# Causal attention over 2,048 positions: query chunks as the outer loop, heads inside

### What is the reference?

```python
Q = (hidden_states @ Wq.T).reshape(b, t, h, d)              # h = 16, d = 8
latent_k = hidden_states @ Wk_down.T                        # l = 64
latent_v = hidden_states @ Wv_down.T
q_lat = jnp.einsum('bthd,hdl->bthl', Q, q_to_latent)
logits = jnp.einsum('bthl,bsl->bhts', q_lat, latent_k) / math.sqrt(l)
logits = jnp.where(causal[None, None], logits, jnp.float32(-1e+30))
attn = jax.nn.softmax(logits, axis=-1)
ctx_lat = jnp.einsum('bhts,bsl->bhtl', attn, latent_v)
heads = jnp.einsum('bhtl,hld->bthd', ctx_lat, v_up)
out = heads.reshape(b, t, h * d) @ Wout.T
x = _layernorm(x + out)
x_mat, w_mat = fp8(x).astype(f16), fp8(weight).astype(f16)
x = _layernorm(x + (x_mat @ w_mat.T + bias))
```

### What was edited?

The outer loop goes over the four chunks of 512 queries, the inner one over the 16 heads; a unit is one head in one chunk (4, 8, 12 or 16 tiles of 128 keys). All loops are unrolled and share one numbering of slots, one slot a score tile. The keys of all heads stay in SBUF; a unit loads its own 512 columns of keys and queries. The maxima of four query blocks are turned by VectorE in 32x32 squares and loaded in four transfers per unit, without TensorE and ScalarE. Score tiles for the maxima use four adjoining banks, and one VectorE instruction reduces two of them. Values are multiplied per batch of four key tiles, in operations of 128 columns. The sums of three heads are copied, spread over their rows by a matmul, inverted, multiplied on GpSimd, and moved into `heads_t` by four transfers, in place of turns on TensorE. The projections, and the ends of chunks 0 to 2, share the three banks of the score tiles inside the loop; the end of chunk 3 follows it.

```diff
-    GROUPS = [[j] for j in range(2 * BC)] + [[8, 9], [10, 11], [12, 13, 14, 15]]
-    UNROLL = 3
-    S_RING, T_RING, P_RING = 3, 3, 3
-    EARLY = 19
...
+    UNITS = [(c, h) for c in range(NC) for h in range(H)]
+    NU = len(UNITS)
+    SIZE = [BC * (c + 1) for c, h in UNITS]
+    F = [sum(SIZE[:u]) for u in range(NU + 1)]
+    NT = F[NU]
+    UNIT_OF = [u for u in range(NU) for _ in range(SIZE[u])]
+    BATCH = BC
...
+    S_RING, T_RING, Q_RING, P_RING, M_RING = 4, 3, 8, 16, 4
+    LEAD = (16, 20, 24, 28)
+    LAG = 6
...
+    PV_AT = {BATCH * n + BATCH - 1 + LAG: n for n in range(NT // BATCH)}
...
+    ATTEND_AT = {SUMS_AT[6 * c + 5] + 14: c for c in range(NC - 1)}
...
+            def load_unit(u):
+                c, h = UNITS[u]
+                s = u % Q_RING
+                sp.wait_ge(q_stored[c], 16 * PARTS)
+                sp.wait_ge(ones_ready, c + 1)
+                if u >= Q_RING:
+                    sp.wait_ge(t_ready, F[u - Q_RING + 1])
+                k_rows = k_dram[h, :, :, tiles_of(c)].rearrange("d j t -> (d j) t").rearrange("(o r) t -> o r t", o=1)
+                sp.dma_start(k_aug[0:ROWS, h, tiles_of(c)],
+                             k_rows.broadcast_to([PARTS, PARTS * D, CW])).then_inc(unit_loaded[s], 16)
+                q_rows = q_dram[h, :, :, tiles_of(c)].rearrange("i d t -> (i d) t").rearrange("(r o) t -> r o t", o=1)
+                sp.dma_start(q_aug[0:ROWS, s, :],
+                             q_rows.broadcast_to([PARTS * D, PARTS, CW])).then_inc(unit_loaded[s], 16)
...
+            def load_max(u):
+                s, m = u % Q_RING, u % M_RING
+                sp.wait_ge(max_turned, u + 1)
+                if u >= Q_RING:
+                    sp.wait_ge(t_ready, F[u - Q_RING + 1])
+                to = q_aug[ROWS:MAXED, s, :].rearrange("p (r g a) -> p r g a", r=BC, a=VW)
+                for g in range(4):
+                    sp.dma_start(to[:, :, g, :], max_rows[g * VW:g * VW + PARTS * BC, m, :]).then_inc(max_loaded[s], 16)
...
+            def move_heads(n):
+                c, t = TRIPLETS[n]
+                rows = (3 if t < 5 else 1) * D
+                sp.wait_ge(normalised, n + 1)
+                if c >= 2:
+                    sp.wait_ge(attn_ready, c - 1)
+                for q in range(BC):
+                    sp.dma_start(heads_t[t * 3 * D:t * 3 * D + rows, c % 2, q * BT:(q + 1) * BT],
+                                 normal[q * VW:q * VW + rows, n % 2, :]).then_inc(heads_moved[n % 2], 16)
...
+            for u in range(Q_RING):
+                load_unit(u)
+            sp.dma_start(wout_sb[:], woutT).then_inc(tail_loaded, 16)
+            sp.dma_start(bias_sb[:], ffn_bias.rearrange("(o e) -> o e", o=1).broadcast_to([BT, E])).then_inc(tail_loaded, 16)
+            sp.dma_start(x_sb[:], x.rearrange("(b p) e -> p b e", p=BT)).then_inc(tail_loaded, 16)
+            for g in SLOTS:
+                for u in range(NU):
+                    if S_LAST_AT[u] + 4 == g:
+                        load_max(u)
+                if g - 7 in PROJECT_AT:
+                    store_parts(PROJECT_AT[g - 7])
+                if g in MOVE_AT:
+                    move_heads(MOVE_AT[g])
+                for u in range(NU - Q_RING):
+                    if F[u + 1] + 1 == g:
+                        load_unit(u + Q_RING)
...
+            def mask_unit(u):
+                base = (F[u + 1] - BC) % P_RING * CW
+                d = probs[:, base:base + BC * (CW + BT)].rearrange("p (r a) -> p r a", a=CW + BT)[:, :, 0:BT]
+                pool.wait_ge(t_exped, F[u + 1])
+                pool.affine_select(out=d, in_=d, compare_op=ALU.is_ge, fill=0.0, base=0,
+                                   pattern=[[0, BC], [1, BT]], channel_multiplier=-1).then_inc(masked, 1)
...
+            def max_tile(i):
+                u = UNIT_OF[i]
+                c, h = UNITS[u]
+                k = i - F[u]
+                if k == 0:
+                    pe.wait_ge(unit_loaded[u % Q_RING], UNIT_LOAD * (u // Q_RING + 1))
+                if i >= S_RING:
+                    pe.wait_ge(s_reduced, REDUCED[i - S_RING])
+                cc, r = k // BC, k % BC
+                w = CW if cc < c else (r + 1) * BT
+                keys = k_aug[0:ROWS, h, cc * CW:cc * CW + w]
+                for m in range(0, BT, COL):
+                    mm = pe.matmul(s_bank[i % S_RING][m:m + COL, 0:w], q_aug[0:ROWS, u % Q_RING, r * BT + m:r * BT + m + COL],
+                                   keys, start=True, stop=True)
+                mm.then_inc(s_ready, 1)
...
+            def score_tile(g):
+                u = UNIT_OF[g]
+                c, h = UNITS[u]
+                j = g - F[u]
+                if j == 0:
+                    pe.wait_ge(max_loaded[u % Q_RING], MAX_LOAD * (u // Q_RING + 1))
+                o = max(j - BC * c, 0) * BT
+                bank = claim(BANK_T[g])
+                for m in range(0, BT, COL):
+                    mm = pe.matmul(bank[m:m + COL, o:CW], k_aug[0:MAXED, h, j * BT + m:j * BT + m + COL],
+                                   q_aug[0:MAXED, u % Q_RING, o:CW], start=True, stop=True)
+                mm.then_inc(t_ready, 1)
...
+            def value_batch(n):
+                u = UNIT_OF[n * BATCH]
+                c, h = UNITS[u]
+                first, last = n * BATCH == F[u], (n + 1) * BATCH == F[u + 1]
+                if first:
+                    pe.wait_ge(v_ready, u + 1)
+                    if h % 3 == 0:
+                        pe.wait_ge(sums_copied, c * 6 + h // 3)
+                pe.wait_ge(t_exped, (n + 1) * BATCH)
+                if last:
+                    pe.wait_ge(masked, u + 1)
+                for g in range(n * BATCH, (n + 1) * BATCH):
+                    j = g - F[u]
+                    for q in range(max(j - BC * c, 0), BC):
+                        p = g % P_RING * CW + q * BT
+                        mm = pe.matmul(o_bank[q * VW:(q + 1) * VW, 0:BT], v_head[:, v_slot(h), j, :], probs[:, p:p + BT],
+                                       start=j == 0 and h % 3 == 0,
+                                       stop=j == BC * c + q and (h % 3 == 2 or h == H - 1))
+                mm.then_inc(p_used, 1)
...
+            def spread_sums(n):
+                bank = claim(BANK_SPREAD[n])
+                pe.wait_ge(sums_copied, n + 1)
+                pe.matmul(bank[:, 0:BT], spread[:, 1 if TRIPLETS[n][1] == 5 else 0, :], sums[:, n % 2, :],
+                          start=True, stop=True).then_inc(sums_spread, 1)
...
+            pe.wait_ge(preset, 6)
             pe.wait_ge(tail_loaded, 64)
+            for g in SLOTS:
+                if 0 <= g < NT:
+                    score_tile(g)
+                if g in PROJECT_AT:
+                    project(PROJECT_AT[g])
+                if g in VALUES_AT:
+                    project_values(VALUES_AT[g])
+                if g in SPREAD_AT:
+                    spread_sums(SPREAD_AT[g])
...
+                for i in range(S_UP_TO[g - 1], S_UP_TO[g]):
+                    max_tile(i)
+                if g in PV_AT:
+                    value_batch(PV_AT[g])
+            attend(NC - 1)
+            turn_y(NC - 1)
+            linear(NC - 1)
...
+            def reduce_pair(i):
+                u = UNIT_OF[i]
+                k = i - F[u]
+                cc, r, b = k // BC, k % BC, i % S_RING
+                scores = s_all[:, b * CW:(b + 2) * CW].rearrange("p (a t) -> p a t", a=2)
+                dve.wait_ge(s_ready, i + 2)
+                dve.tensor_reduce(tile_max[:, u % M_RING, r:r + 2, cc], scores, AX.X, ALU.max).then_inc(s_reduced, 1)
...
+            def turn_max(u):
+                m = u % M_RING
+                dve.wait_ge(max_split, 4 * (u + 1))
+                if u >= M_RING:
+                    w = u - M_RING
+                    dve.wait_ge(max_loaded[w % Q_RING], MAX_LOAD * (w // Q_RING + 1))
+                dve.transpose(max_rows[:, m, :], max_parts[:, m, :]).then_inc(max_turned, 1)
```

More of the change, by code:

```diff
@@ new lines, in postln_block_kernel @@
+    ENDING = 40
+    for g in range(NT, NT + ENDING):
+        S_UP_TO[g] = NT
+    SLOTS = range(START, NT + ENDING)
+    S_LAST_AT = [min(g for g in SLOTS if S_UP_TO[g] >= F[u + 1]) for u in range(NU)]
+    TURN_AFTER = [min(NT, F[u + 1] + 4) - 1 for u in range(NU)]
+    REDUCED = []
+    for u, (c, h) in enumerate(UNITS):
+        for k in range(SIZE[u]):
+            REDUCED.append((REDUCED[F[u] - 1] if u else 0) + (k // 2 + 1 if k < BC * c else 2 * c + k - BC * c + 1))
+    PV_AT = {BATCH * n + BATCH - 1 + LAG: n for n in range(NT // BATCH)}
@@ new lines, in postln_block_kernel @@
+    SUMS_AT = [F[u + 1] - 1 + LAG for u in LAST_UNIT]
+    COPY_SUMS_AT = {g + 1: n for n, g in enumerate(SUMS_AT)}
+    SPREAD_AT = {g + 3: n for n, g in enumerate(SUMS_AT)}
+    INVERT_AT = {g + 4: n for n, g in enumerate(SUMS_AT)}
+    NORMALISE_AT = {g + 5: n for n, g in enumerate(SUMS_AT)}
+    MOVE_AT = {g + 6: n for n, g in enumerate(SUMS_AT)}
+    PROJECT_AT = {}
```

(237 more changed lines are left out.)

792 lines of the change are left out of this document (206 added, 586 removed).

### What does the profiler show before the change?

The page is one execution under the profiler, slowest core; times in us unless marked ns, Lnnn a source line. Parts: engine busy times, 40 slices in busy tenths (PEclk is TensorE's granted clock), DMA queues, the critical chain, the costliest instruction groups (busy, mean ns, idle before and its releaser), DMA issues.

```text
span 513.5 us, 10370 instructions
## 1 busy us (share of the span) xinstructions
PE 478.3 (93%) x3488; PEld 188.2 (37%) x3488; DVE 400.3 (78%) x1060; ACT 340.0 (66%) x737; POOL 113.2 (22%) x374
## 2 busy tenths in 40 slices
PE   5589999999999999999999999999999999988950
PEld 2343334343424342433333343434343424335630
DVE  4789888888888888888888788888888888833466
ACT  3500676767667667676776677677667766777796
POOL 8020121211212121212121222212131212131141
PEclk9775799999999999999999999999999999999975
DMA  4543010101010101010010101010101010000003
GB/s 125 177 136 97 1 47 3 47 2 47 2 46 1 46 1 44 3 32 15 7 40 6 40 1 46 1 46 1 46 2 46 2 48 2 1 2 1 3 1 82
DMA packets 10810, 16.63 MB, mean 32 GB/s; under 512 B 1729, under 2 KB 7809, under 8 KB 10785
## 3 DMA queue, kind: packets, MB, share of 16 engines
q1 hardware_dynamic: 10417, 15.08, 9.5%
q0 software_dynamic: 368, 1.25, 1.0%
HBM read 11.93 MB, written 4.19 MB: 31 GB/s over the span
## 4 chain that ended last, share of the span: by engine, by line
PE 87%; DVE 4%; ACT 4%; DMA 2%; issue 1%; SPq 1%; ACTq 0%; DVEq 0%
PE o_bank L674 30%; PE t_bank L648 28%; PE s_bank L636 23%; DVE tile_max L879 2%; PE s_bank L759 1%; ACT y L552 1%; PE t_bank L612 1%; ACT probs L477 1%; PE misc L683 1%; DVE masked_scores L876 1%; PE o_bank L759 1%; DVE rest L854 1%; DMA xT_sb<-in_xT 1%; ACT z L552 1%; PE misc L690 1%
## 5 line engine op out<-in xcount | busy, mean ns | idle before, releaser
L477 ACT ACTIVATE probs<-t_bank 128x512 f32<-128x512 f32 (+3 forms) x640 | 299.5, 536 | 126.5 <-PE t_bank L648 123.2
L879 DVE TENSOR_REDUCE tile_max<-s_bank 128x1 f32<-128x512 f32 x384 | 251.3, 686 | 36.0 <-PE s_bank L636 33.5
L636 PE MATMUL s_bank<-k_aug,q_aug 96*128 96x512 bf16 (+3 forms) x640 | 226.5, 363 | 8.8 <-DMA q_aug<-q_parts_dram 6.5
L648 PE MATMUL t_bank<-q_aug,k_aug 128*128 128x512 bf16 (+3 forms) x640 | 215.9, 353 | 3.9 <-ACT probs L477 3.5
L674 PE MATMUL o_bank<-probs,v_head 128*32 128x128 f32 (+3 forms) x1740 | 163.4, 425 | 0.0
L876 DVE CUSTOM_DVE_ANT_0 masked_scores<-s_bank,mask 128x128 f32<-128x128 f32 (+3 forms) x256 | 122.1, 486 | 34.9 <-PE s_bank L636 34.9
L395 POOL TENSOR_SCALAR_AFFINE_SELECT probs<-probs 128x128 f32<-128x128 f32 x256 | 73.4, 294 | 304.7 <-ACT probs L477 302.1
L648 PEld LDWEIGHTS t_bank<-q_aug,k_aug 128*128 128x128 bf16 x640 | 60.6, 98 | 160.3 <-ACT probs L477 90.7
L636 PEld LDWEIGHTS s_bank<-k_aug,q_aug 96*128 96x128 bf16 x640 | 63.3, 99 | 71.9 <-DVE tile_max L876 17.1
L674 PEld LDWEIGHTS o_bank<-probs,v_head 128*32 128x32 f32 x1740 | 44.7, 108 | 52.4 <-ACT probs L477 27.3
L876 DVE DVE_READ_ACCUMULATOR2_ANT tile_max<- 128x1 f32 x256 | 21.5, 84 | 0.0
(11 more groups left out here) (120 smaller groups left out, 177.3 us busy)
## 6 DMA issues: line engine op xcount, KB each, us to landing
k_aug<-k_parts_dram SPq DMA_DIRECT2D x15, 288.0 KB
q_aug<-q_parts_dram SPq DMA_DIRECT2D x45, 96.0 KB
q_parts_dram<-q_parts SPq DMA_DIRECT2D x4, 384.0 KB, 2.9
k_parts_dram<-k_parts SPq DMA_DIRECT2D x4, 384.0 KB, 3.2
xT_sb<-in_xT SPq DMA_DIRECT2D x4, 256.0 KB, 4.8
x_sb<-in_x POOLq DMA_DIRECT2D x1, 1024.0 KB, 8.5
out<-z SPq DMA_DIRECT2D x4, 256.0 KB, 2.5
k_aug<-k_parts_dram SPq DMA_DIRECT2D x4, 72.0 KB
```

What stands on the lines that cost most here:

```text
L477: act.activation(probs[:, (b * NG + n) % P_RING, col + o:col + CW], t_bank[(b * NT + u) % T_RING][:, o:CW], ACT.Exp).then_inc(t_exped[b], 1)
L636: pe.matmul(bank[:, 0:w], q_aug[0:PAD, b, i * BT:(i + 1) * BT], k_aug[0:PAD, b, c * CW:c * CW + w], start=True, stop=True).then_inc(s_read ...
L648: pe.matmul(t_bank[(b * NT + u) % T_RING][:, o:CW], k_aug[:, b, j * BT:(j + 1) * BT], q_aug[:, b, c * CW + o:(c + 1) * CW], start=True, st ...
L879: ins = dve.tensor_reduce(top, scores, AX.X, ALU.max)
```

### How fast was the old version?

| | before |
|---|---|
| time, median of 3 runs | 513.78 us (513.67 to 514.24) |
| span of the profiled execution | 513.5 us |
| PE, busy share of the span | 478.3 us, 93% |
| DVE | 400.3 us, 78% |
| ACT | 340.0 us, 66% |
| POOL | 113.2 us, 22% |
| DMA | 16.63 MB, 32 GB/s over the span |
| chain of work that ended last | PE 87%, DVE 4%, ACT 4%, DMA 2% |

### What was expected?

The prediction took the queue that issues transfers as the new limit, its loss falling in chunk 0. 513.8 us - 24 (values) + 20 (work in the loop) + 24 (issues) + 5 (start) - 3 (tail) gave about 536 us, range 503 to 557.

### Faster or slower?

Change in run time: +25.9%.

The changed kernel takes 648.3 us (median of 4 runs, 643.4 to 650.5) against 513.8 us: 1.259 times as long, with a 95% interval of 1.254 to 1.264. The profiled execution took 643.4 us, with a span of 641.6 us.

A forecast was written before the change was run, and what follows sets the result against it.

The forecast's parts named there:

- the price of small issues: SyncE's queue: small issues estimated at 0.45 us, 7.3 issues or 3.9 us a unit; chunk 0 takes 62 us, 24 lost.
- the claim that chunks 1 to 3 hide them: Chunks 1 to 3: units have more work than the 3.9 us of issuing and hide it, so no loss there.
- the cost of the work put into the loop: Loop: sums, projections and ends put into it give about 20 us of TensorE's time back.
- the saving in the values: Values in operations of 128 columns instead of up to 512: 25.5 us a head, 1.5 us saved each, 24 us.
- Start and end: Scores begin near 46 us against 52, one head's maxima not done: 5 us lost; tail has one chunk's ends: 3 us less.
- the 5 us put down for maxima not yet done by then: Start of the loop: scores begin without one head's maxima done, 5 us lost.
- The way to 500 us: Small transfers issue in a third of the time, chunk 0 at VectorE's pace, ends fit score gaps: about 500 us; faster 0.27.

### Why was the prediction wrong?

The prediction was 536 us, between 503 and 557, on the ground that issuing transfers would be the new limit in chunk 0 (the first 512 queries) and that values in smaller operations would save 24 us. The direction and the named limit were right, the size was not: 648.3 us. Four steps fell short: the price of small issues, the claim that chunks 1 to 3 hide them, the cost of the work put into the loop, and the saving in the values. By the numbers below they come to about 29, 28, 40 and 18 us of the 112 us missing (an estimate; they overlap a little in chunk 0).

The main cause of the measured time is the way of the row maxima: four small transfers per unit (one head in one chunk) through SyncE's one queue, at 0.70 us an issue, which the scores wait for. With these transfers left out the kernel took 574.8 us, 73.5 us less. The other cause is the sums of the heads, the projections and the ends of chunks, which were put into the loop and share the three banks of the score tiles: with the spreading of the sums gone as well the kernel took 560.7 us, and with projections and ends gone too 514.5 us. These 60.3 us and the 73.5 us together come to the 134 us lost. What is left, scores, maxima, values and one end, takes as long as the whole kernel before did, though that one also did the projections, the sums and all four ends; so the bare loop is no faster.

- **Issues of small transfers: mis-sized.** They were put at 0.45 us, somewhat over half of a load's. They took 0.70 us (median of 256) for 0.8 KB, a load of 72 KB 0.71 to 0.82 us: the cost of an issue differs little between the two. The moves of heads are 1.5 per unit (96 for 64 units), not 1.3. The unit cost 5.8 us of issuing instead of 3.9, and chunk 0 took 90.9 us instead of the 62 forecast. That the issues bound it was tested three ways: with the maxima's transfers left out chunk 0 took 51.7 us, with one transfer per unit instead of four 62.8 us (the kernel 587.4), and with the loads issued by ScalarE's queue and four pieces as before 69.5 us (the kernel 613.4). The Trainium skill, in "Perfetto Trace Analysis", section What "DMA-bound" means, says that a kernel can be bound on the issuing engine's sequencer, whose track is then solid DMA slices. The trace agrees: SyncE's issues fill 79 of chunk 0's 91 us while the DMA engines' share is 0.10 to 0.15. The Trainium skill's "DMA: Bandwidth & Descriptors", section Issuing engines are not separate DMA queues, calls the issue time that several engines save usually small beside the transfer itself. Here one issue took 0.70 us, and a piece of maxima landed 1.7 us after its issue began; moving the loads to another queue gave 35 us.

- **"Chunks 1 to 3 have more work than that and hide it": the step that failed outright.** It compared rates, but the maxima also have a way to go after they are turned. The first piece starts up to 1.7 us after the turn (4.3 us in the first unit of chunk 1), three pieces take 2.2 us, and the last one has landed 1.7 to 2.2 us after its issue began: 3.9 to 6.1 us in most units. When they were turned, most units had six score tiles ahead of them, about 4 us at TensorE's full pace (an estimate: a unit of 12 tiles takes 8.1 us). TensorE waited for maxima 11.5 us in chunk 1, 6.5 in chunk 2 and 0.3 in chunk 3, so only the last chunk nearly hid them. Without the maxima's transfers chunks 1 to 3 took 101.5, 151.1 and 196.2 us instead of 118.2, 157.2 and 201.0, 28 us in all. With the maxima taken 8 tiles earlier there, they gained 23 us.

- **The starved stage also ran at a lower clock: not in the prediction.** In chunk 0 the granted clock was 0.71 and 0.59, a mean of stretches at 2.4 and at 1.2 GHz, in which TensorE waited for maxima again and again; in the run without their transfers it was 1.00 from 60 to 98 us. A diagonal batch of values took 1.87 us at 142 us, where a late one took 1.01. TensorE's records fill 62.0 us of chunk 0, and 46.1 us in the run without the transfers. So the clock has at most about 16 of the 39 us between these two (an estimate), and none where the chain runs through issues alone. How much it has was not separated.

- **Sums, projections and ends in the loop: mis-sized.** 20 us were counted, as TensorE's own time. Leaving them out gave 60.3 us. Their own records on TensorE come to some 31 us in the kernel without the maxima's transfers, about 11 of them the sums'. For the sums the rest is shown: a score bank is held until VectorE has inverted them, VectorE comes to that behind a reduction of 1.2 us, and TensorE waited 12.9 us for it in all. In every third unit of chunks 1 to 3 this and the matmul cost 1.1 to 1.6 us, which vanished when the matmul was left out. For projections and ends (46.2 us) it was not separated what is their own work, what is waiting for a bank and what is the clock.

- **Values in operations of 128 columns save 24 us: not so.** At full pace a head's four units take 2.3 + 5.2 + 8.1 + 11.0 = 26.6 us, against 27.0 before and 25.5 forecast. A diagonal batch of ten operations takes 1.01 us, as a full one of sixteen does; its share had been taken by count. With the long first units of the chunks nothing is left of it: from the first exponential to the last the bare loop took 441 us, the kernel before 435 us.

- **Start and end slightly off.** The first exponential came at 48.6 us (46 forecast), since the loop waits for x; the 5 us put down for maxima not yet done by then were not measured by themselves. From the last exponential the kernel took 25.7 us, where it took 26.5 before; 3 us less had been forecast.

- **The way to 500 us** asked for issues at a third of the price and for ends that fit into gaps of the scores. Issues of small transfers cost as much as those of loads, and leaving out projections and ends gave 46.2 us; neither holds.

### What carries over to other kernels?

Count the issues per step and multiply by the longest that the trace shows for any transfer, however small; if that exceeds the step's work, the queue is the limit. Here one transfer in place of four gave 61 us, the loads on another queue gave 35 us, and 8 tiles more lead gave 28 us. A full queue also delays what is urgent: in chunk 0 a unit's maxima stood 7.6 us (median) behind other issues. So small urgent transfers need a queue with room, or a lead that covers their whole way. Before work is moved into a loop, count how long it holds the loop's banks, including the wait for the engine that empties them, not only the time of the engine that fills them.

### What was not expected of the hardware?

Issue time on SyncE: 0.70 us for 0.8 KB, 0.75 us for 3 KB and 0.71 to 0.82 us for 72 KB (medians). One value batch on four column groups of 32 columns takes 1.01 us with ten operations (four of them in one group) and with sixteen (four in each).
